# Finishing the last expert and the next normalization by tile, and taking the gates from sorted logits, in a two-layer macaron kernel

**Profiler page.** How to read it: one execution, slowest core, us unless ns; L and a number is a source line. 1 busy time by engine, 2 the same in 40 slices (tenths; PEclk the granted TensorE clock), 3 DMA queues, 4 the chain that set the end, 5 groups by cost and what they waited for, 6 DMA issues and landing times.

```text
span 101.3 us, 1988 instructions; the slowest of 8 cores (100.8 to 101.3 us)
## 1 busy us (share of the span) xinstructions
PE 93.7 (93%) x700; PEld 87.9 (87%) x700; DVE 74.9 (74%) x267; ACT 65.6 (65%) x143; POOL 7.4 (7%) x19
## 2 busy tenths in 40 slices
PE   5999999999999999899999999999999979888680
PEld 5997999999899998889987999999999968756470
DVE  5535778869596689737875897788899886883872
ACT  5155938745745691867628798777777648957660
POOL 1000000045000000019600000000000000000000
PEclk9999999999999999999999999999999999999999
DMA  2999999990000000000000000084000000000001
GB/s 63 201 261 298 327 319 312 336 341 32 0 3 6 0 0 0 0 0 6 0 0 0 3 0 0 15 180 177 0 0 0 6 0 0 0 0 0 0 3 52
DMA packets 2473, 7.45 MB, mean 74 GB/s; under 512 B 280, under 2 KB 800, under 8 KB 2336
## 3 DMA queue, kind: packets, MB, share of 16 engines
q1 hardware_dynamic: 2464, 7.33, 24.0%
HBM read 7.19 MB, written 0.14 MB: 72 GB/s over the span
## 4 chain that ended last, share of the span: by engine, by line
PE 84%; DVE 9%; ACT 3%; issue 2%; DVEq 0%
PE y L1028 16%; PE z L963 8%; PE z L965 7%; PE z L964 7%; PE y L950 5%; PE y L955 4%; PE z L971 4%; PE y L963 2%; PE y L964 2%; PE y L965 2%; DVE xh L536 2%; PE y L1122 2%; PE z L1057 1%; PE SA L986 1%; PE z L1190 1%
## 5 line engine op out<-in xcount | busy, mean ns | idle before, releaser
L396 ACT ACTIVATE hidden<-z,early_params 128x256 f32<-128x256 f32 x72 | 30.0, 471 | 14.6 <-PE z L965 13.5
L963 PE MATMUL z<-xT_hi,w_hi 128*128 128x256 f32 x64 | 19.3, 301 | 0.0
L965 PE MATMUL z<-xT_hi,w_lo 128*128 128x256 f32 x64 | 18.0, 281 | 0.0
L964 PE MATMUL z<-xT_lo,w_hi 128*128 128x256 f32 x64 | 18.0, 281 | 0.0
L1028 PE MATMUL y<-w_raw,hidden 128*128 128x128 f32 x144 | 17.5, 276 | 0.0
L1028 PEld LDWEIGHTS y<-w_raw,hidden 128*128 128x128 f32 x144 | 16.8, 192 | 0.2
L963 PEld LDWEIGHTS z<-xT_hi,w_hi 128*128 128x128 f32 x64 | 12.1, 189 | 0.3 <-issue 0.2
L964 PEld LDWEIGHTS z<-xT_lo,w_hi 128*128 128x128 f32 x64 | 12.1, 189 | 0.1
L965 PEld LDWEIGHTS z<-xT_hi,w_lo 128*128 128x128 f32 x64 | 12.1, 188 | 0.0
L719 DVE TENSOR_TENSOR h_lo<-hidden,h_hi 128x512 fp32r<-128x512 f32 x14 | 9.6, 689 | 2.0 <-ACT h_hi L424 1.8
L658 DVE SCALAR_TENSOR_TENSOR x_res<-y,half_gates,x_res 128x128 f32<-128x128 f32 x18 | 5.5, 345 | 3.3 <-PE y L1028 3.2
(11 more groups left out here) (239 smaller groups left out, 188.8 us busy)
## 6 DMA issues: line engine op xcount, KB each, us to landing
w_raw<-w SPq DMA_DIRECT2D x8, 512.0 KB, 10.8
side_params<-side SPq DMA_DIRECT2D x1, 1221.0 KB, 15.1
w_raw<-w SPq DMA_DIRECT2D x2, 256.0 KB, 4.5
w_bc<-w_rows SPq DMA_DIRECT2D x1, 512.0 KB, 5.3
w_bc<-w_rows SPq DMA_DIRECT2D x1, 384.0 KB, 5.9
early_params<-early SPq DMA_DIRECT2D x1, 171.0 KB, 2.7
x_res<-x SPq DMA_DIRECT2D x1, 128.0 KB, 2.4
out<-x_res SPq DMA_DIRECT2D x2, 64.0 KB, 1.5
```

Of the source, the lines that this page charges most:

```text
L396: last = act.activation(h_of(q, i + n2), z[j % Z_BANKS][:, n2 * TOK:(n2 + 1) * TOK], ACT.Silu, bias=bias1(q, i + n2))
L963: pe.matmul(dst, hi, m_hi, start=start, stop=False)
L964: pe.matmul(dst, hi, m_lo, start=False, stop=False)
L965: return pe.matmul(dst, lo, m_hi, start=False, stop=stop)
```

**Starting point.**

| | before |
|---|---|
| time, median of 3 | 103.12 us |
| the profiled execution | 103.06 us, span on its slowest core 101.3 us |
| TensorE products busy | 93.7 us (93% of the span) |
| VectorE, ScalarE, GpSimd busy | 74.9, 65.6, 7.4 us |
| chain that ended last | TensorE 84%, VectorE 9%, ScalarE 3%, issue 2% |
| granted TensorE clock | 0.996 to 1.0 on every core |

**Reference program.**

```python
x = x + 0.5 * ffn(layernorm(x))          # first mixture
x = x + attn(layernorm(x))               # state space
x = x + 0.5 * ffn(layernorm(x))          # second mixture, same weights
x = x + 0.5 * channel_mixing(layernorm(x))
x = x + splat_attention(layernorm(x))
x = x + 0.5 * channel_mixing(layernorm(x))

def ffn(x):                               # 128 -> 512 -> 128, shared expert and 8 experts
    gates = softmax(relu(x @ Wr1 + br1) @ Wr2 + br2)
    tg, ti = top_k(gates, 2); tg = softmax(tg / 2)
    out = silu(x @ Ws1 + bs1) @ Ws2 + bs2
    for e in range(8):
        w = sum(tg * (ti == e))
        out += w[:, None] * (silu(x @ We1[e] + be1[e]) @ We2[e] + be2[e])

def attn(x):                              # inner layernorm, then the selective state space
    xn = layernorm(x) * gamma + beta
    xb, z = split(xn @ W_in); x_act = silu(conv3(xb) + conv_b)
    delta = softplus(x_act @ W_xp @ W_dt + b_dt)
    ... scan over the tokens ...
    return ((C * h + x_act * D_skip) * silu(z)) @ W_out + x
```

**Modification.** The last expert's two tiles go to two banks and are signalled one by one; VectorE adds each to x by itself and makes its statistics, square root (ScalarE), reciprocal and normalized tile by tile, and TensorE turns each when it is there. Before the first turn there are no products made only to keep the clock, between the turns three (ten before both until now). The two copies of the setup products go from ScalarE to VectorE, behind the two tiles of xn_pad. In the first mixture the high parts of the second layer's weights are copied two pairs earlier, and VectorE makes the low parts ahead of the additions of experts 5, 6 and 7 instead of behind. In both mixtures the gates are computed from the eight sorted logits, straight from the bank: no separate maximum, no second sort; the two chosen weights come from one sum and one difference of the selection masks (the gates are held doubled, and the factors that use them are halved).

```diff
             def gate_tanh_logits(f):
-                act.wait_ge(logits_read, f + 1)
+                act.wait_ge(gate_shift, f + 1)
...
+        f_last = (y[LAST % Y_BANKS], SA)
+        def f_out(q, t):
+            return f_last[t][:, 0:P] if q == LAST else tile(y[q % Y_BANKS], t)
...
-                act.wait_ge(ln_stats, TILES * (LN_A + 1))
-                act.activation(a_sd2[:, :], mv[:, :, 1], ACT.Sqrt, bias=eps2_col[:, :], scale=1.0 + EPS)\
-                    .then_inc(a_sd2_made, 1)
+                for t in range(TILES):
+                    act.wait_ge(ln_stats, TILES * LN_A + t + 1)
+                    act.activation(a_sd2[:, t:t + 1], mv[:, t, 1:2], ACT.Sqrt, bias=eps2_col[:, :], scale=1.0 + EPS)\
+                        .then_inc(a_sd2_made, 1)
                 deviation(LN_A)
-                act.wait_ge(setup_mm, 1)
-                act.activation(prod[:, :, :], z[2][:, 0:3 * P].rearrange("p (a b) -> p a b", a=3), ACT.Copy).then_inc(setup_done, 1)
-                act.activation(l_moving[:, S:S + P], tile(z[2], 3), ACT.Copy).then_inc(l_moving_made, 1)
                 act.preload_act_table_set(SILU)
...
+                dve.wait_ge(logits_mm, f + 1)
+                for t in range(TILES):
+                    last = dve.max(lg_top[:, t, :], SF[:, t * E:(t + 1) * E])
+                last.then_inc(gate_step, 1)
+                dve.wait_ge(gate_step, g + 1)
+                dve.tensor_tensor(lg[:, :, :], lg_top[:, :, :], lg_top[:, :, 0:1].to_broadcast([P, TILES, E]),
+                                  ALU.subtract).then_inc(gate_shift, 1)
+                for t in range(TILES):
+                    last = dve.max_index(top_at[:, t, :], lg_top[:, t, :], SF[:, t * E:(t + 1) * E])
+                last.then_inc(logits_read, 1)
...
             def gate_weights(f):
+                for t in range(TILES):
+                    dve.scalar_tensor_tensor(gates[:, t, 1:Q], pick_diff[:, t, :], th_diff[:, t:t + 1], pick_sum[:, t, :],
+                                             ALU.mult, ALU.add).then_inc(gate_w, 1)
+                dve.wait_ge(gate_w, TILES * (f + 1))
+                dve.tensor_scalar(half_gates[:, :, :], gates[:, :, :], 0.25, None, ALU.mult).then_inc(gate_half, 1)
...
+            def take_last(t):
+                dve.wait_ge(f_y, LAST + t + 1)
+                dve.wait_ge(f_added, f_adds(LAST) - TILES + t + 1)
+                dve.scalar_tensor_tensor(tile(x, t), f_out(LAST, t), half_gates[:, t, LAST:Q], tile(x, t),
+                                         ALU.mult, ALU.add).then_inc(x_done, 1)
...
                 first_split(6)
+                second_low(3)
                 take(5)
-                second_low(3)
                 first_split(7)
+                second_low(4)
                 take(6)
-                second_low(4)
                 first_split(8)
-                take(7)
                 second_low(5)
                 second_low(6)
-                take(8)
+                take(7)
...
-                statistics(LN_A)
-                dve.wait_ge(a_sd2_made, 1)
-                dve.reciprocal(a_r2[:, :], a_sd2[:, :]).then_inc(a_rstd2, 1)
-                dve.wait_ge(a_rstd2, 1)
-                normed(LN_A, a_r2)
-                one_over_deviation(LN_A)
+                take_last(0)
+                tile_statistics(LN_A, 0)
+                tile_moments(LN_A, 0)
+                take_last(1)
+                tile_statistics(LN_A, 1)
+                inner_rstd(0)
+                tile_moments(LN_A, 1)
+                inner_normed(0)
+                inner_rstd(1)
+                inner_normed(1)
                 for t in range(TILES):
                     dve.wait_ge(ln_T, TILES * LN_A + t + 1)
                     dve.tensor_scalar(xn_pad[:, t * P + 1:(t + 1) * P + 1], xh_T[t][:, 0:P], sp_("gamma"), sp_("beta"),
                                       ALU.mult, ALU.add).then_inc(a_xn, 1)
+                dve.wait_ge(setup_mm, 1)
+                dve.tensor_copy(prod[:, :, :], z[2][:, 0:3 * P].rearrange("p (a b) -> p a b", a=3)).then_inc(setup_done, 1)
+                dve.tensor_copy(l_moving[:, S:S + P], tile(z[2], 3)).then_inc(l_moving_made, 1)
+                one_over_deviation(LN_A)
...
-                            last = pe.matmul(tile(y[q % Y_BANKS], t), h_of(q, i, t * P, (t + 1) * P), raw(2, q, i),
+                            last = pe.matmul(f_out(q, t), h_of(q, i, t * P, (t + 1) * P), raw(2, q, i),
                                              start=i == 0, stop=i == IT - 1)
-                    last.then_inc(f_y, 1)
+                        if q == LAST or t == TILES - 1:
+                            last.then_inc(f_y, 1)
...
                 setup()
-                keep_clock(WARM["a"], z[0])
-                turn(LN_A, (xh_T,))
+                for t in range(TILES):
+                    keep_clock(WARM["a"][t], z[0])
+                    pe.wait_ge(ln_xh, TILES * LN_A + t + 1)
+                    pe.transpose(xh_T[t][:, 0:P], tile(xh, t), ident).then_inc(ln_T, 1)
                 keep_clock(WARM["n"])
...
-WARM = {"a": 10, "n": 2, ...}
+WARM = {"a": (0, 3), "n": 2, ...}
-HIGH_AT = {2 * q + 3: q for q in SECOND_SPLITS}
+HIGH_AT = {2 * q + 1: q for q in SECOND_SPLITS}
```

More of the change, by code:

```diff
@@ L161, in macaron_kernel @@
         r1 = sb("r1", [RH + 1, TOK])
-        lg_max, lg, lg_top = sb("lg_max", [P, TILES]), sb("lg", [P, TILES, E]), sb("lg_top", [P, TILES, 8])
-        th, ex_num, ex_den, ex_rden = (sb(n, [P, TILES, E]) for n in ("th", "ex_num", "ex_den", "ex_rden"))
+        lg, lg_top = sb("lg", [P, TILES, E]), sb("lg_top", [P, TILES, E])
+        th, ex_den, ex_rden = (sb(n, [P, TILES, E]) for n in ("th", "ex_den", "ex_rden"))
         ex, ex_sum, ex_rec = sb("ex", [P, TILES, E]), sb("ex_sum", [P, TILES]), sb("ex_rec", [P, TILES])
-        ex_top = sb("ex_top", [P, TILES, 8])
         top_at, top_atf = sb("top_at", [P, TILES, 8], U32), sb("top_atf", [P, TILES, 2])
         diff0, diff, th_diff = sb("diff0", [P, TILES]), sb("diff", [P, TILES]), sb("th_diff", [P, TILES])
-        tw = sb("tw", [P, TILES, 2])
         expert_no_i, expert_no = sb("expert_no_i", [P, E], I32), sb("expert_no", [P, E])
         pick = [sb(f"pick{n}", [P, TILES, E]) for n in range(2)]
-        pickw = [sb(f"pickw{n}", [P, TILES, E]) for n in range(2)]
+        pick_sum, pick_diff = sb("pick_sum", [P, TILES, E]), sb("pick_diff", [P, TILES, E])
         gates, half_gates, wT = sb("gates", [P, TILES, Q]), sb("half_gates", [P, TILES, Q]), sb("wT", [Q, TOK])
@@ L232, in macaron_kernel @@
         xT_copied, xT_hi_made, xT_split = sem("xT_copied"), sem("xT_hi_made"), sem("xT_split")
-        router_mm, router_relu, logits_mm, logits_read = (
-            sem(n) for n in ("router_mm", "router_relu", "logits_mm", "logits_read"))
+        router_mm, router_relu, logits_mm, gate_shift, logits_read = (
+            sem(n) for n in ("router_mm", "router_relu", "logits_mm", "gate_shift", "logits_read"))
         gate_step, gate_tanh, gate_diff, gate_w, gate_half = (
@@ L563, in router_hidden @@
                     .then_inc(router_relu, 1)
[L565 to L573, removed]
+            GATE = 12
             def gate_top(f):
                 g = GATE * f
+                dve.wait_ge(logits_mm, f + 1)
[8 more added lines that the diff above has]
+                last.then_inc(logits_read, 1)
                 dve.wait_ge(logits_read, f + 1)
-                for t in range(TILES):
-                    last = dve.max(lg_top[:, t, :], lg[:, t, :])
-                last.then_inc(gate_step, 1)
+                dve.tensor_copy(top_atf[:, :, :], top_at[:, :, 0:2]).then_inc(gate_step, 1)
                 dve.wait_ge(gate_step, g + 2)
[L583 to L588, removed]
                 for n in range(2):
@@ L597, in gate_softmax @@
                 dve.wait_ge(gate_tanh, 2 * f + 1)
-                dve.tensor_scalar(ex_num[:, :, :], th[:, :, :], 1.0, None, ALU.add).then_inc(gate_step, 1)
                 dve.tensor_scalar(ex_den[:, :, :], th[:, :, :], -1.0, 1.0, ALU.mult, ALU.add).then_inc(gate_step, 1)
-                dve.wait_ge(gate_step, g + 8)
+                dve.wait_ge(gate_step, g + 4)
+                dve.tensor_tensor(pick_sum[:, :, :], pick[0][:, :, :], pick[1][:, :, :], ALU.add).then_inc(gate_step, 1)
+                dve.wait_ge(gate_step, g + 5)
@@ L601, in gate_softmax @@
                 dve.reciprocal(ex_rden[:, :, :], ex_den[:, :, :]).then_inc(gate_step, 1)
+                dve.tensor_tensor(pick_diff[:, :, :], pick[0][:, :, :], pick[1][:, :, :], ALU.subtract)\
+                    .then_inc(gate_step, 1)
+                dve.wait_ge(gate_step, g + 7)
+                dve.scalar_tensor_tensor(ex[:, :, :], th[:, :, :], 1.0, ex_rden[:, :, :], ALU.add, ALU.mult)\
+                    .then_inc(gate_step, 1)
                 dve.wait_ge(gate_step, g + 9)
-                dve.tensor_tensor(ex[:, :, :], ex_num[:, :, :], ex_rden[:, :, :], ALU.mult).then_inc(gate_step, 1)
```

(49 more changed lines are left out.)

**Outcome.** New time over old: 0.9894, so faster.

| | before | after |
|---|---|---|
| time, median of 7 | 103.12 us (102.95 to 103.39) | 101.97 us (101.91 to 102.67) |
| span of the slowest core, profiled | 101.3 us | 100.2 us |
| spans of the eight cores, mean | 101.1 us | 99.9 us |
| granted clock by core | 0.996 to 1.0 | 0.995 to 1.0 |

The ratio is 0.9894, 95% interval 0.9875 to 0.9913: 1.06% or 1.09 us less by the ratio, between 0.90 and 1.29 us; the medians differ by 1.15 us.

A forecast was written before the change was run, and what follows sets the result against it. TensorE was taken to bound both mixtures and one chain the passage between them; the second xn_pad 0.95 us earlier, less a possible 0.1 us delay, gave about 0.85 us less: 102.25 us, range 101.85 to 102.8.

The forecast's parts named there:

- the two copies: On VectorE, behind the xn_pad tiles: some 0.8 us, falling into its idle time before the next product is back.
- the table load: ScalarE, head of the state space: starts at about 40.8 instead of 41.51, ends near 42.05 as the first gate input arrives.
- the last expert's first tile would be added and measured under the products of the second: End of first mixture: tile 0 is there about 0.9 us before tile 1, its addition and statistics hidden under tile 1's products.
- the sum had 2.68: Passage after the last product at 39.17: tile 1's chain leads to the second xn_pad near 41.85, 0.95 us earlier.
- an allowance of 0.1: Same passage: VectorE's work ahead, low parts and two additions, may delay tile 1 by 0.1 us.
- reciprocal and normalization of tile 1: Same passage: after the square root to 40.5, these end at 41.05, counted from the last product at 39.17.
- before the change everything waited for VectorE's chain: Passage between the mixtures, old kernel: one chain of addition, statistics, square root and normalization leads from 39.17 to 42.80.
- the gates' shorter chain is worth nothing because TensorE bounds the mixtures: Both mixtures: VectorE's gate chain, about 0.9 us shorter in each, runs beside TensorE's products and counts nothing.
- a falling clock is the way to lose: Head and start of second mixture: fewer unread products let the clock fall to 1.2 GHz, about 104 us; slower 0.04.

**Why the prediction was right, and where its picture was wrong.**

The forecast was 102.25 us with 101.85 to 102.8; measured were 101.97 us against 103.12 (1.06% less by the ratio, interval 0.87 to 1.25%). By the traces, 0.87 us of it lie in the passage between the first mixture and the state space, 0.31 us in the first mixture, and nothing in what follows.

**The main cause: the head of the state space ends 0.87 us earlier (2.82 instead of 3.69 us from the first setup product to the second xn_pad), and it takes three edits together to get it.** In that passage the last expert's results are added to x, normalized and turned, and the state space can't start before. The work by tile takes VectorE's chain out of the way, the missing unread products let TensorE's turns follow it, and the low weight parts moved forward leave VectorE free for the first tile. With ten unread products left in front of the turns, the work by tile shortened the head by 0.07 us. With fewer of them and without the work by tile it gained 0.15 us (none before the first turn, three between) or 0.23 us (six before it). With the low parts back behind the additions, 0.73 of the 0.87 us were lost. None of them alone comes near the sum. Two edits were not tried apart: the high weight parts copied two pairs earlier, which went with the low parts, and the two copies moved from ScalarE to VectorE. For the copies an estimate can be made: in the kernel before they started 0.2 us behind the setup products (40.64 to 40.85) and took 0.63 us. On ScalarE in the changed kernel they would so end at about 41.3, the table load behind them at about 42.6 instead of 41.70, and the second activation, which started at 42.73, would be late by about 0.1 us.

**That the last expert's first tile would be added and measured under the products of the second: right.** It was added at 38.10 and measured from 38.48, while the products ran to 38.95; the other was added at 38.99, and the second xn_pad ended 2.75 us behind the last product, where the sum had 2.68 and an allowance of 0.1. Term by term: reciprocal and normalization of tile 1 ended 1.92 us behind the last product (forecast 1.88), the table load ended at 41.70 (forecast 42.05) and did not hold up the first activation behind it, which started at 41.83, and the two copies took 0.55 and 0.28 us (forecast 0.8 together) in time that VectorE had free.

**That before the change everything waited for VectorE's chain: wrong.** The prediction let the addition, the statistics and the normalization of both tiles lead to 42.80, and thought of the unread products only as something that holds the clock. In the kernel before, both tiles were normalized at 41.59, and the turn came at 41.84, behind 1.20 us of unread products that had started at 40.64. The sum was right all the same, because it set the new chain, worked out from the last product, against the measured end of the old one. That was luck as far as the picture goes: the change happened to take the ten products away, for which the prediction had counted no gain. Had only the products been trimmed or only the work been split by tile, the same picture would have forecast nothing for the one and most of the gain for the other, and the runs show 0.15 to 0.23 us and 0.07 us of head.

**That the gates' shorter chain is worth nothing because TensorE bounds the mixtures: in the first mixture this term was mis-sized, by about 0.3 us in the traces.** The chain itself became 0.97 us shorter on VectorE (forecast 0.9), and in the second mixture it was worth nothing, as forecast: 28.16 us before and after. In the first, TensorE's slices stand at nine tenths or more, but a slice is 2.5 us long and hides waits of 0.06 to 0.5 us. Before the change TensorE waited for weight parts that VectorE had split late. On the profiled core a split ended at 14.75 us and the product that needs it began at 14.91; on core 2 the split ended at 14.55, and TensorE had stood idle:

```profile
14.70 0.36 PE L963 MATMUL z<-xT_hi,w_hi 128*128 128x256 f32 x1 [0.33 <-DVE w_lo L642]
```

The softmax of the gates stands ahead of that split and took 1.46 us of VectorE; it takes 1.18 now, and on the changed kernel's slowest core the split ends at 14.32, 0.6 us before its product. The stretch from the first second-layer product to the setup products fell from 27.46 to 27.15 us. The new gates alone, in the kernel before, brought it to 27.25; the old gates, in the changed kernel, put it back to 27.58. With the new gates it took 27.15 to 27.29 us in four kernels, with the old ones 27.43 to 27.68 in four, and each four has both orders of the weight parts, so the order does not account for the gain. In the time this was not resolved: alone, the new gates gave a ratio of 0.9999 (0.9974 to 1.0024), while the changed kernel with the ten unread products back, whose head was only 0.07 us shorter, gave 0.9959 (0.9933 to 0.9985). How much of the 1.15 us in the time is theirs stays open within that.

**That a falling clock is the way to lose: right as a danger, and near.** In the changed kernel the clock held at 2.4 GHz through the head, and TensorE has no pause there longer than 0.2 us. In two variants with a pause of its products before the first turn (0.55 us with the low parts back behind the additions, 0.76 us in the kernel before with fewer unread products) it fell to 1.2 GHz on one of eight cores of the profiled execution, and on one to four cores in 12 of the 14 executions. That core then took 11.37 and 11.54 us for a stretch of 10.01 us, and the kernels measured 1.0008 and 1.0123 of the time before, though their heads were shorter by 0.14 and 0.15 us. In the two executions in which no core's clock fell, the kernel with the low parts back took 102.54 and 102.68 us against 103.17. The forecast price, 104 us or 0.9% over the time before, was somewhat low: the worse of the two took 104.8 against 103.53 us, 1.2% more.

**What to carry to other kernels.**

Products that nobody reads are work in an in-order queue: after every change that makes their successor ready earlier, look whether the successor is ready before they end, and keep just as many as cover the pause. Several edits to one chain must be judged together, since each alone can be worth almost nothing while another still holds the end. A busy share of nine tenths does not show that an engine never waits; follow one stretch from product to product on all cores before calling another engine's time free.

**What the hardware showed that was not expected.**

**A pause of 0.76 us can cost the clock, and not on every core.** In the kernel before with no unread products ahead of the first turn and three between the turns, TensorE idled from 40.30 to 41.06 us on one core, went back to work, and had a granted clock of 0.61 from 42 to 43 us and 0.50 in the two microseconds behind; the other seven cores had the same pause (0.75 or 0.76 us) and kept the clock. As the time is that of the slowest core, one is enough: this kernel took 104.13 to 105.18 us in four executions, in each of which the clock fell on one to four cores, against 103.53 before. With six unread products in that pause, no core's clock fell in ten executions.

**GpSimd held up VectorE for 1.3 us.** On the profiled core of the kernel before, in the first mixture (the timelines of the two engines):

```profile
22.81 1.96 DVE L642 TENSOR_TENSOR w_lo<-w_raw,w_hi 128x512 fp32r<-128x512 f32 x1
```

```profile
22.94 1.28 POOL L327 TENSOR_TENSOR conv_in<-side_params 128x128 f32<-128x128 f32 x3
```

The same subtraction takes 0.69 us elsewhere. Its row begins 0.13 us ahead of these three products, but behind two other GpSimd instructions that ran from 22.46 to 22.98. It took 1.96 or 1.97 us on five of the eight cores, and a cast there 1.67 us on a sixth. The Trainium skill, in SBUF — State Buffer, section Who interferes with whom, says that a VectorE instruction with two SBUF inputs contends with a GpSimd instruction that reads SBUF, and that the loser is blocked and not merely slowed; a subtraction longer by 1.27 us, beside GpSimd's products of 1.28, agrees. In the profile of the changed kernel the subtraction took 0.69 to 0.81 us and ended before GpSimd's products began, on all eight cores: on the slowest it ran from 22.75 to 23.46 us and GpSimd's products began at 23.47. GpSimd also began its work on the parameters later in that run (first instruction at 21.16 to 22.16 us by core, 20.95 to 21.87 before), so chance in the loading may have a part; no run separates the two. TensorE had lost only about 0.1 us to it: on the two cores whose VectorE was not held up (2 and 7) the first mixture took 27.71 and 27.57 us, longer than the mean of 27.46.
